# Attention stage of a gated cross-attention network: each part of the output projection one group of heads later in TensorE's order

### What is the reference?

```python
def _L1_xattn_ref(hidden_states, encoder_hidden_states, Wq, Wk, Wv, Wo, q_norm_w, k_norm_w):
    q = (hidden_states @ Wq).reshape(B, S, N_HEADS, HEAD_DIM)          # 16 x 112 x 16 x 128
    k = (encoder_hidden_states @ Wk).reshape(B, S_enc, N_KV_HEADS, HEAD_DIM)   # 16 x 375 x 4 x 128
    v = (encoder_hidden_states @ Wv).reshape(B, S_enc, N_KV_HEADS, HEAD_DIM)
    q, k = rms_norm(q, q_norm_w), rms_norm(k, k_norm_w)
    k, v = jnp.repeat(k, groups, axis=2), jnp.repeat(v, groups, axis=2)        # groups = 4
    scores = jnp.einsum('bqhd,bkhd->bhqk', q, k) * scale
    probs = jax.nn.softmax(scores, axis=-1)
    out = jnp.einsum('bhqk,bkhd->bqhd', probs, v).reshape(B, S, N_HEADS * HEAD_DIM)
    return out @ Wo
x = x + jnp.tanh(g_xattn[1]) * _L1_xattn_ref(_layernorm(x, axis=-1), ctx_2048, ctx_2048, ...)
```

### What does the change do?

TensorE projects group t in slot 2t+6 and no longer in slot 2t+4: between its weighting and its projection stands the weighting of group t+1. The function finished(u) moves by the same two slots, so the residual, the moments, the normalization and the stores of a tile are counted from the new place. The loops run two slots further. The splitting of the output (out_hi, out_lo) stays at the head of slot 2t+4, and no buffer changes.

```diff
@@ phase_c_attention
     AHEAD, RING, RAW = 4, 4, 2
+    LAG = 6
@@
     def finished(u):
 
-        t, odd = divmod(u - 4, 2)
+        t, odd = divmod(u - LAG, 2)
         b, g = divmod(t, G)
-        return tile_of(b) if u >= 4 and not odd and g == G - 1 and b < B else None
+        return tile_of(b) if u >= LAG and not odd and g == G - 1 and b < B else None
@@ gpsimd, and the same line in vector
-            for u in range(SLOTS + 8):
+            for u in range(SLOTS + 10):
@@ tensor
-            for u in range(SLOTS + 3):
+            for u in range(SLOTS + 5):
                 for n in (2 * u, 2 * u + 1):
                     if n < HEADS:
                         turn(n)
                 for n in (2 * u + AHEAD, 2 * u + AHEAD + 1):
                     if n < HEADS:
                         scores(n)
-                if u % 2 and u >= 3:
+                if u % 2 and 3 <= u < SLOTS + 3:
                     weigh((u - 3) // 2)
-                if u % 2 == 0 and u >= 4:
-                    project((u - 4) // 2)
+                if u % 2 == 0 and u >= LAG:
+                    project((u - LAG) // 2)
```

### What does the profiler show before the change?

One profiled execution on the slowest core, in us unless ns is written; L12 is line 12 of the kernel. 1 busy time (PEld: TensorE's weight loads), 2 busy tenths in 40 slices (PEclk: granted clock), 3 DMA queues, 4 the chain that ended last, 5 costly groups with the idle time before them and its releaser, 6 DMA issues. The chain is left out here.

```text
span 2202.3 us, 37459 instructions
## 1 busy us (share of the span) xinstructions
PE 2045.8 (93%) x13368; PEld 1687.4 (77%) x13368; DVE 1362.3 (62%) x2426; ACT 1160.5 (53%) x3066; POOL 757.6 (34%) x920
## 2 busy tenths in 40 slices
PE   6999999999989999999789977999989999799997
PEld 4777777777768888888668866888877888678875
DVE  6767676767534534653355546777777777366664
ACT  4666666666633333543243436666666666255543
POOL 2425335335221000000024436666666666022221
PEclk9999999999999999999989988999999999899997
DMA  5435355444292200100144342233332332321010
GB/s 152 152 96 181 115 152 176 129 138 134 82 323 81 78 14 1 68 29 1 39 133 119 114 132 79 72 103 97 94 95 73 100 92 72 105 62 43 26 35 26
DMA packets 199307, 210.08 MB, mean 95 GB/s; under 512 B 65616, under 2 KB 139792, under 8 KB 198624
## 3 DMA queue, kind: packets, MB, share of 16 engines
q1 hardware_dynamic: 199136, 207.83, 31.1%
HBM read 128.13 MB, written 79.66 MB: 94 GB/s over the span
## 5 line engine op out<-in xcount | busy, mean ns | idle before, releaser
L1719 POOL TENSOR_TENSOR c_probs<-c_probs,c_rsum 112x375 f32<-112x375 f32 x256 | 209.3, 838 | 186.1 <-DVE c_rsum L1844 186.1
L1781 ACT ACTIVATE c_probs<-c_score,c_nmax 112x375 f32<-112x375 f32 x256 | 147.2, 575 | 166.9 <-DVE c_nmax L1839 166.9
L1198 ACT ACTIVATE b_silu<-b_gate,b_ug_scale 128x512 f32<-128x512 f32 (+1 forms) x64 | 40.7, 636 | 250.1 <-PE b_up L1304 250.0
L1255 DVE SCALAR_TENSOR_TENSOR b_hidden<-b_up,b_ug_scale,b_silu 128x512 f32<-128x512 f32 (+1 forms) x64 | 43.7, 683 | 204.1 <-ACT b_silu L1198 204.1
L1428 POOL TENSOR_TENSOR q_x_ve<-q_x_mv,keep_ln_eps 128x1 f32<-128x1 f32 x14 | 2.7, 191 | 444.9 <-DVE q_x_mv L1505 444.9
L521 ACT ACTIVATE a_probs<-a_score,a_nmax 112x375 f32<-112x375 f32 x256 | 144.7, 576 | 4.6 <-DVE a_nmax L681 4.5
L2129 POOL TENSOR_TENSOR f_probs<-f_probs,f_rsum 112x448 f32<-112x448 f32 x64 | 59.7, 933 | 231.1 <-DVE f_rsum L2250 230.8
L1839 DVE TENSOR_REDUCE c_nmax<-c_score 112x1 f32<-112x375 f32 x256 | 136.9, 536 | 1.7 <-PE c_score L1923 1.7
L892 PEld LDWEIGHTS a_turned<-keep_ident,a_probs 112*125 112x125 f32 x768 | 110.3, 188 | 34.1 <-issue 21.9
L1932 PEld LDWEIGHTS c_turned<-keep_ident,c_probs 112*125 112x125 f32 x768 | 106.3, 193 | 35.9 <-POOL c_probs L1719 18.6
L892 PE MATMUL a_turned<-keep_ident,a_probs 112*125 112x112 f32 x768 | 133.7, 283 | 0.0
(11 more groups left out here) (306 smaller groups left out, 6002.1 us busy)
## 6 DMA issues: line engine op xcount, KB each, us to landing
q<-q_qT SPq DMA_DIRECT2D x14, 1024.0 KB
c_q_raw<-q SPq DMA_DIRECT2D x64, 224.0 KB
k<-ab_stage SPq DMA_DIRECT2D x16, 752.0 KB
c_k_raw<-k SPq DMA_DIRECT2D x64, 188.0 KB, 2.5
v<-ab_stage SPq DMA_DIRECT2D x48, 250.0 KB
c_v_raw<-v SPq DMA_DIRECT2D x64, 187.5 KB
ab_lead<-in_ctx_dram SPq DMA_DIRECT2D x16, 672.0 KB
wug<-a_ug_turned SPq DMA_DIRECT2D x32, 256.0 KB, 2.3
```

Source lines behind the costliest of these rows:

```text
L1719: pool.tensor_tensor(probs[:, n % AHEAD, :], probs[:, n % AHEAD, :], rsum[:, n % (2 * H):n % (2 * H) + 1].broadcast_to([S, T]), ALU.mult). ...
L1781: act.activation(probs[:, n % AHEAD, :], score[n % AHEAD][0:S, 0:T], ACT.Exp, bias=nmax[:, c:c + 1], accum_out=sums[:, c:c + 1]).then_inc( ...
```

### What were the times without the change?

| what | value |
|---|---|
| time, median of 3 runs | 2205.32 us (2201.53 to 2205.82) |
| the profiled execution's own time | 2203.96 us |
| its span in the profile | 2202.3 us |
| mean granted clock of TensorE | 0.973 |
| TensorE busy (matmul) | 2045.8 us, 93% |
| VectorE busy | 1362.3 us, 62% |
| ScalarE busy | 1160.5 us, 53% |
| GpSimd busy | 757.6 us, 34% |

### Faster or slower?

Run time stayed within half a per cent, down by 0.15%.

The changed kernel takes 2200.84 us (median of 20 runs, 2197.52 to 2203.52) against 2204.38 us for the kernel before in the same series (20 runs, 2201.34 to 2207.18). The ratio is 0.9985, 95% interval 0.9978 to 0.9992: 3.5 us faster (1.8 to 4.8 us), 0.15%.

The account below looks back on a forecast made before the run. The prediction took VectorE's ordered chain with ScalarE to bound the attention stage; body 0 plus tail 1.3 us gave 2205.3 - 1.3 = 2204.0 us, between 2198 and 2208 us in 8 of 10 cases.

Parts of the forecast that it names:

- TensorE's 94.6% of busy time is not the limit: Attention stage: VectorE's ordered chain with ScalarE fills it, 76.6 + 24.2 = 100.8 of 100 us, so TensorE's 29.2 us stay lost.
- The freed time goes to the turns: At TensorE's turns: the wait for the split probabilities should grow from 15.6 to about 40 us.
- The body of the stage gives 0: Attention stage before its tail: TensorE, freed before the projection, meets the same chain later, so the term is 0.
- The tail gives 1.3 us: Before the last projection: the projection of the group before fills TensorE's 1.29 us wait, giving about 1.3 us back.
- The rival by which the time would rise: Low half of the keys turns long in half of 64 groups: 25 us more, 2230 us; chance of slower 0.08.

### Why the small gain was forecast rightly, and where its size was missed

**The main cause.** In the attention stage VectorE's ordered chain with ScalarE sets the pace, and TensorE's waits are what it has left over. The change took away all of TensorE's waits before the projection, 29.2 us, and the time fell by 3.5 us, from 2204.38 to 2200.84 us: by the traces some 2.5 us of it at the end of the stage, where VectorE has run out of work, and about 1 us in its body. Two opposite runs show which engine sets the pace. With 52 us of TensorE's projection work left out, in the old order, the kernel took 2199.15 us, 4.9 us less, and the wait before the projection grew from 29.2 to 58.6 us. With 24.7 us less of VectorE's key operations and all of TensorE's work kept, it took 2183.53 us, 20.5 us less, and the same wait shrank to 11.7 us.

**TensorE's 94.6% of busy time is not the limit: right, though the sum behind it does not show it.** The prediction added VectorE's busy share (76.6 of 100 us) and its waits for ScalarE (24.2 of 100 us) to 100.8, and took it that neither wait ends on TensorE. The sum mixed two stretches: the waits came from 560 us, were spread over 510, and held 5.60 us of the tail in which ScalarE itself stood waiting for TensorE. In the one stretch from 1750 to 1850 us of the kernel before, VectorE's waits are 18.4 + 2.7 + 1.9 + 0.3 us, and 76.6 + 23.3 = 99.9. A full sum does not single VectorE out, though. TensorE's is as full, 94.6 + 5.4 = 100. What separates the two is on whom the waits end. The first two rows are from 1750 to 1850 us, the third from 1345 to 1905 us:

```profile
DVE c_rsum L1844 <- ACT c_probs L1781: 18.4, 23, 0.8
...
PE c_y L1957 <- DVE c_oT_lo L1858: 5.4, 9, 0.9
...
ACT c_probs L1781 <- DVE c_nmax L1839: 161.1, 244, 1.7
```

TensorE waits for VectorE, VectorE for ScalarE's exponentials, and ScalarE's exponentials for VectorE's maxima: the chain closes without TensorE. The runs bear it out. Timed from one low half of the keys on VectorE to the next, most groups of four heads take 8.77 or 8.9 us in the old order, in the new one, and with the third projection pass left out.

**The freed time goes to the turns: right in place, too large in size.** The prediction said that TensorE's wait for the split probabilities would grow from 15.6 to about 40 us. It grew to 27.7 us. Another 6.4 us became a wait that was not foreseen: the first projection of a tile of 128 tokens now waits for the residual of the tile before, which stands on VectorE at the end of the preceding slot. TensorE's weight loads for the turns also show 35.7 us of waits that name no releaser, against 10.4 us before.

**The body of the stage gives 0: missed by about 1 us.** From the first to the last low half of the keys the stage took 544.89 us before and 543.07 us after, 1.8 us less. Three things make up 1.6 us of it. First, in one group of the kernel before TensorE's granted clock was 0.50, that is 1.2 of 2.4 GHz, for 6 us, behind 4 us in which TensorE had been busy for 2.12 us. This is that stretch in the kernel before (columns: stretch, length, busy time of PE, PEld, DVE, ACT and POOL, then the clock):

```profile
1628.00:1632.00 4.00, 2.12 (x13) 1.67 (x12) 3.17 (x10) 2.91 (x8) 2.08 (x3) 0.94 0.66 189
1632.00:1638.00 6.00, 6.00 (x20) 5.49 (x20) 4.23 (x11) 4.57 (x13) 4.20 (x7) 0.50 0.06 20
```

Here TensorE did hold up VectorE's chain. The weighting of the values (c_outp) came late, and ScalarE and VectorE behind it. The first row is ScalarE's, the second VectorE's:

```profile
1638.65 0.55 ACT L1800 ACTIVATE c_oT_hi<-c_outp 128x448 fp32r<-128x448 f32 x1 [0.60 <-PE c_outp L1942]
...
1639.23 0.62 DVE L1858 TENSOR_TENSOR c_oT_lo<-c_outp,c_oT_hi 128x448 fp32r<-128x448 f32 x1 [0.89 <-ACT c_oT_hi L1800]
```

That group took 8.71 us where its like took 8.04 us: 0.67 us. The changed kernel shows no such group. Neither do two kernels that kept the old order there, the one with the projections of the last batch alone moved, whose body took 543.46 us, and the one with the third pass left out; so this part is an event of one execution and not a sure gain. Second, in 11 groups with a short key operation the new order takes 0.04 us less, 0.4 us in all (8.00 or 8.12 us against 8.04 or 8.16 us); the kernel with the third projection pass left out gains the same 0.04 us, which points to TensorE being less late. Third, two of the residual operations on VectorE waited 0.31 us each in every kernel with the old placement and in none with the new one, and their groups took 8.90 us and not 9.15 us, 0.5 us together. The trace names no releaser for that wait, and its cause stays open; a third wait like it, 0.32 us, falls into the tail. The second and third parts, 0.9 us, are the gain of the body that recurs.

**The tail gives 1.3 us: the term that was mis-sized.** From the last low half of the keys to the last residual the stage took 30.50 us before and 28.05 us after, 2.45 us less. The prediction counted the one wait of TensorE before the last projection (1.29 us) and overlooked that the two projections ahead of it wait too, 0.84 and 1.29 us, at a time when VectorE has no keys and no maxima left and TensorE is the late engine. With the four projections of the last batch alone moved the kernel took 2201.99 us against 2204.04 us, 2.1 us less (0.2 to 4.2 us), and its tail took 28.86 us against 30.50 us. The three waits add up to 3.4 us, and 2.45 us of them came back.

**The forecast of 2204.0 us** was 3.2 us above the measured 2200.84 us: 1.2 us from the tail, about 1 us from the body, and 0.9 us because the kernel before itself ran at 2204.38 us in the larger series and not at 2205.32 us. The measured gain is 2.7 times the forecast one. It lies inside the forecast range and within 0.2% because both leave room for such a factor. The mechanism was foreseen; that the size passed owes something to luck.

**The rival by which the time would rise** was 25 us more from the low half of the keys taking 1.90 us instead of 1.13 us in half of the groups. Its price was too high to begin with: only 12 of the 64 operations were short in the kernel before, so no more than 12 x 0.77 = 9 us were at stake. It did not happen either: the sum over 64 groups was 108.8 us before and 108.9 us after. The short ones moved one group later with the operations that end a tile.

### What carries over to other kernels?

Before a wait on the busiest engine is priced at its length, list the waits of each engine over the same stretch and follow them to the engine that ends them. Busy time and waits filled the stretch on TensorE and on VectorE alike, so the sum alone says nothing; the engine on which the chain of waits closes is the limit. Here that was VectorE with 76.6% busy and not TensorE with 94.6%. Then test it: take work from either engine and see which time moves. Also look at the ends of the stage separately. There the other engines run out of work, a wait of the last engine counts in full, and all of its waits there have to be counted, not only the last.

### What did the runs show of the hardware?

The low half of the keys, VectorE's tensor_tensor with both inputs in SBUF, costs far more than its columns. It took 1.90 us for 376 columns and 1.51 us for 8 while GpSimd scaled the probabilities, and 0.55 us for 376 columns at the head of the stage, with GpSimd idle. The first row is VectorE's at the head, the others GpSimd's and VectorE's in a later group of the kernel before:

```profile
1315.52 0.55 DVE L1834 TENSOR_TENSOR c_k_lo<-c_k_raw,c_k_hi 128x376 fp32r<-128x376 f32 x1 [6.65 <-ACT c_k_hi L1768]
...
1607.60 1.58 POOL L1719 TENSOR_TENSOR c_probs<-c_probs,c_rsum 112x375 f32<-112x375 f32 x2 [1.03 <-DVE c_rsum L1844]
...
1607.69 1.90 DVE L1834 TENSOR_TENSOR c_k_lo<-c_k_raw,c_k_hi 128x376 fp32r<-128x376 f32 x1 [0.17 <-ACT c_k_hi L1768]
```

It started 0.09 us behind GpSimd's pair of scalings (1607.60 to 1609.18 us) and ended at 1609.59 us, 0.41 us behind them. Spans on GpSimd are rough in the profile, but its next operation starts at 1609.13 us. With 8 columns the pair ran from 1607.10 to 1608.69 us and the key operation ended at 1608.70 us. So it stood nearly still until both scalings were through, for 1.90 - 0.55 = 1.35 us.

By the Trainium skill (SBUF — State Buffer, section "Who interferes with whom"), a VectorE instruction with two SBUF inputs contends with a GpSimd instruction that reads SBUF, the port pair that they share is an exclusive lock, and issue order decides who blocks. These traces agree: GpSimd issued first, and VectorE was the one that stood still. Here the stop lasted over two scalings that ran back to back.

In the 12 groups with the short key operation it took 1.13 us, and the pair of scalings 1.89 us and not 1.58 us in all of those whose two scalings the trace holds. That would fit a key operation let in between the two scalings; what decides it, the traces do not show. No run here moved the key operation away from the scalings, so what the stage would gain by that was not measured.
